# Router logits interleaved with the shared expert's units, one graph's norm moved into the last attention unit, and the first weight half run for two token tiles before the second

**Trace summary.** The page is one execution under the profiler, slowest core; times in us unless marked ns, Lnnn a source line. Parts: engine busy times, 40 slices in busy tenths (PEclk is TensorE's granted clock), DMA queues, the critical chain, the costliest instruction groups (busy, mean ns, idle before and its releaser), DMA issues.

```text
span 1235.3 us, 26120 instructions
## 1 busy us (share of the span) xinstructions
PE 1182.8 (96%) x7801; PEld 1086.5 (88%) x7802; DVE 800.9 (65%) x1688; ACT 578.3 (47%) x1310; POOL 663.2 (54%) x793
## 2 busy tenths in 40 slices
PE   4989999999999998999999989999999999999996
PEld 1978999898999998999998889999999999999896
DVE  5889799987988778308979254443555545454642
ACT  2567677576757677334333343322333333342431
POOL 3776567555555656245544645454555555555552
PEclk9989999998999989899999999999999999999998
DMA  6311121311221241611111264554665656665543
GB/s 199 107 38 44 35 63 53 97 51 36 70 74 39 67 182 44 213 18 21 24 18 18 48 200 96 140 146 79 147 150 140 157 140 157 146 151 145 144 77 59
DMA packets 50685, 118.35 MB, mean 96 GB/s; under 512 B 10800, under 2 KB 11824, under 8 KB 50608
## 3 DMA queue, kind: packets, MB, share of 16 engines
q0 software_dynamic: 18832, 43.26, 19.1%
q1 hardware_dynamic: 31776, 74.10, 17.8%
HBM read 85.23 MB, written 32.11 MB: 95 GB/s over the span
## 4 chain that ended last, share of the span: by engine, by line
PE 75%; DVE 11%; issue 5%; POOL 2%; ACT 2%; DMA 2%; DVEq 1%; ACTq 0%; SPq 0%; POOLq 0%
PE o_ps L1407 13%; PE o_ps L1588 8%; PE o_ps L1589 8%; PE o_ps L1590 8%; PE tr_ps L1392 7%; PE f_ps L1603 5%; PE f_ps L1605 5%; PE f_ps L1604 5%; DVE attention L1009 3%; PE f_ps L1613 2%; PE tr_ps L1575 2%; PE tr_ps L1588 1%; PE tr_ps L1589 1%; PE tr_ps L1590 1%; DMA out_rows<-t_sb,sidx 1%
## 5 line engine op out<-in xcount | busy, mean ns | idle before, releaser
L483 POOL TENSOR_SCALAR attention<-attention,mx 128x512 f32<-128x512 f32 x256 | 189.1, 742 | 170.1 <-DVE mx L1009 168.0
L1588 PE MATMUL o_ps<-split,xT_hi 128*128 (+1 forms) x720 | 241.8, 336 | 3.8 <-DVE xT_lo L1318 3.1
L1589 PE MATMUL o_ps<-split,xT_hi 128*128 (+1 forms) x720 | 233.8, 325 | 0.0
L1590 PE MATMUL o_ps<-split,xT_lo 128*128 (+1 forms) x720 | 232.6, 323 | 0.0
L631 POOL DMA_INDIRECT out_rows<-t_sb,sidx x72 | 121.1, 1682 | 168.7 <-DVE t_sb L1332 101.7
L694 ACT ACTIVATE attention<-tr_ps 128x512 f32<-128x512 f32 x256 | 153.1, 601 | 121.6 <-PE tr_ps L1392 119.9
L998 DVE SCALAR_TENSOR_TENSOR f_ps<-f_ps,scol,t_sb 128x512 f32<-128x512 f32 x256 | 180.7, 752 | 11.7 <-ACT f_ps L687 7.1
L1392 PE MATMUL tr_ps<-ident,attention 128*128 128x128 f32 x1024 | 163.4, 284 | 11.5 <-POOL attention L483 10.7
L1314 DVE TENSOR_TENSOR hid<-sg,o_ps 128x352 f32<-128x352 f32 x73 | 38.0, 520 | 188.1 <-ACT sg L845 187.7
L1407 PEld LDWEIGHTS o_ps<-feat_even,attention 128*128 128x128 f32 x1024 | 135.3, 203 | 11.5 <-issue 9.7
L1588 PEld LDWEIGHTS o_ps<-split,xT_hi 128*128 128x128 f32 x720 | 135.9, 189 | 7.7 <-issue 6.8
(11 more groups left out here) (251 smaller groups left out, 2204.6 us busy)
## 6 DMA issues: line engine op xcount, KB each, us to landing
w_stage<-in_experts SPq DMA_DIRECT2D x36, 704.0 KB, 5.6
t_sb<-t_rows SPq DMA_DIRECT2D x64, 256.0 KB, 3.2
w_stage<-in_experts SPq DMA_DIRECT2D x18, 768.0 KB, 6.6
x_sb<-in_x SPq DMA_DIRECT2D x4, 1024.0 KB, 7.0
out_rows<-x_sb SPq DMA_DIRECT2D x4, 1024.0 KB, 5.8
xn_rows<-x_sb SPq DMA_DIRECT2D x4, 1024.0 KB, 4.7
out_rows<-t_sb POOLq DMA_DIRECT2D x16, 256.0 KB, 4.0
out_rows<-t_sb,sidx POOLq DMA_INDIRECT x72, 4.8
```

The lines of the kernel that those rows point to most:

```text
L483: nc.gpsimd.tensor_scalar(ring[:, r % RING, :], ring[:, r % RING, :], -1.0, mx[:, r % RING:r % RING + 1], ALU.mult, ALU.add).then_inc(shif ...
L1588: nc.tensor.matmul(bank, xT_hi[:, i, k, :], hi, start=(k == 0), stop=False)
L1589: nc.tensor.matmul(bank, xT_hi[:, i, k, :], lo, start=False, stop=False)
L1590: last = nc.tensor.matmul(bank, xT_lo[:, i, k, :], hi, start=False, stop=(k == KC - 1))
```

**Starting point.**

| | before |
|---|---|
| median of 3 runs | 1237.05 us (1235.32 to 1238.05) |
| profiled execution, its own time | 1236.98 us |
| its span | 1235.3 us |
| mean granted TensorE clock | 0.982 of full speed |

**Task.**

```python
def _layernorm(x, axis=-1, eps=1e-05):
    m = jnp.mean(x, axis=axis, keepdims=True)
    v = jnp.var(x, axis=axis, keepdims=True)
    return (x - m) / jnp.sqrt(v + eps)
...
        def gat_layer(x, adj, W, a_self, a_neigh, b):
            feat = jnp.einsum('nf,hfo->hno', x, W)
            attn_self = jnp.einsum('hno,ho->hn', feat, a_self)
            attn_neigh = jnp.einsum('hno,ho->hn', feat, a_neigh)
            e = attn_self[:, :, None] + attn_neigh[:, None, :]
            e = jax.nn.leaky_relu(e, LRELU_ALPHA)
            e = e + MASK_VAL * (1.0 - adj)[None, :, :]
            alpha = jax.nn.softmax(e, axis=-1)
            out = jnp.einsum('hnm,hmo->hno', alpha, feat) + b[:, None, :]
            out = jnp.transpose(out, (1, 0, 2)).reshape(out.shape[1], -1)
            return jax.nn.elu(out)
...
        def _combine_weights(xt, gate_w):
            T = xt.shape[0]
            scores = jax.nn.softmax(xt @ gate_w.T, axis=-1)
            group_scores = scores.reshape(T, G, E // G).max(axis=-1)
            _, gidx = jax.lax.top_k(group_scores, TOPK_GROUP)
...
            w, eidx = jax.lax.top_k(masked, K)
...
        Bq, Sq, _ = x.shape
        xt = x.reshape(-1, H)
        cw = _combine_weights(xt, gate_w)
        out = jnp.zeros_like(xt)
        for e in range(E):
            a = _swiglu(xt @ expert_up_w[e].T)
            out = out + cw[:, e:e + 1] * (a @ expert_down_w[e].T)
        out = out + _swiglu(xt @ shared_up_w.T) @ shared_down_w.T
        return out.reshape(Bq, Sq, H)
    x = x + _L0_xattn_ref(ctx_512, _layernorm(x, axis=-1), ...)
    x = x + _L0_ffn_ref(_layernorm(x, axis=-1), ...)
```

**Change tried.** All logits now come from one function that TensorE calls behind the up product of the first eight shared units: two tiles in each (tiles 0 to 7 in units 0 to 3, one of graph 2 and one of graph 3 in each of units 4 to 7), and they stay in PSUM, in one bank, until VectorE reads them all for the softmax; the copies to `score` are gone. Graph 2's statistics and norm move from behind the last attention tile into the eighth unit (tiles 14 to 26 of 32), and its four transposes to tiles 25 to 31 of that unit. ScalarE copies graph 3's transposes through bank 0 of `f_ps`. The first four shared units change from (tile 0, half 0), (0, 1), (1, 0), (1, 1) to (0, 0), (1, 0), (0, 1), (1, 1); tile 1's down products use bank 1. ScalarE splits the first piece of the second half ahead of the last values of the attention and the second piece ahead of the first silu; GpSimd makes the low parts of the first two tiles after the last attention tiles.

```diff
--- before.py
+++ after.py
@@ -32,8 +32,7 @@
     TILES = NU * R
     TAIL = 24
     STEPS = (6, 10)
-    NORM_STEPS = NC + 1
-    EARLY, LATE = (0, 1), (2, 3)
+    EARLY, LAST = (0, 1, 2), 3
 
 
     T = G * N
@@ -240,23 +239,29 @@
         def mix_ps(h):
             return o_ps[:, h % 2, 0:NC * FEAT].rearrange("p (c o) -> p c o", c=NC)
 
-        NORM_IN = {4: 0, 7: 1}
+        NORM_IN = {4: (0,), 7: (1, 2)}
         first_step, end_step = [0] * (NU + 1), [0] * (NU + 1)
         norm_step = {}
         for u in range(NU + 1):
             first_step[u] = end_step[u - 1] if u else 0
-            if u - 1 in NORM_IN:
-                norm_step[NORM_IN[u - 1]] = first_step[u]
-                first_step[u] += NORM_STEPS
+            for g in NORM_IN.get(u - 1, ()):
+                norm_step[g] = first_step[u]
+                first_step[u] += NC
             end_step[u] = first_step[u] + (STEPS[UNITS[u][1]] if u < NU else 0)
         unit_of = {gl: u for u, gl in enumerate(UNITS)}
-        NORM_TURN_AT, NORM_LOGITS_AT = (1, 3, 5, 7), (9, 10)
+        NORM_TURN_AT = ((1, 3, 5, 7), (1, 3, 5, 7), (25, 27, 29, 31))
+        UNIT_ORDER = [(0, 0), (1, 0), (0, 1), (1, 1)] + [(t, v) for t in range(2, TT) for v in range(SH)]
+        LOGITS_AT = [tuple(range(2 * s, 2 * s + 2)) for s in range(NC)] + [(2 * NC + c, 3 * NC + c) for c in range(NC)]
         SPLIT_HIGH_AT, SPLIT_LOW_AT = 8, 16
         SHARED_X_AT = (23, 25)
         SPLIT_COLS = [(p, c, min(c + N, b)) for p, (a, b) in enumerate(PIECES) for c in range(a, b, N)]
         TERMS_AT, TURN_AT, TURNED_AT, TURNED_LOW = 12, 13, (1, 3, 5, 7), 6
         FEATURES_AT = ((16, 19, 22, 25), (17, 21, 25, 29))
         EVAC_LAG, BIAS_LAG = 2, 5
+
+        def down_bank(t):
+
+            return f_ps[:, 1 if t == 1 else 2, :]
 
         def up_bank(n, part):
 
...
@@ -574,8 +580,8 @@
                 n = (r - R * (NU - 1) - SPLIT_LOW_AT) // 2
                 if r % 2 == 0 and 0 <= n < len(SPLIT_COLS):
                     first_split_low(n)
-                if r in (TILES - 2, TILES - 1):
-                    shared_x_low(r - TILES + 2, r - TILES + 2)
+                if r in (TILES, TILES + 1):
+                    shared_x_low(r - TILES, r - TILES)
 
             def shared_gate(s):
 
@@ -732,15 +738,11 @@
             def copy_normal(g, at):
 
                 n = norm_step[g]
-                if at in NORM_TURN_AT:
-                    c = NORM_TURN_AT.index(at)
+                if at in NORM_TURN_AT[g]:
+                    c = NORM_TURN_AT[g].index(at)
                     act.wait_ge(prep_done, n + c + 1)
                     act.wait_ge(xn_out[g], 16)
                     nc.scalar.activation(tile_T(NC * g + c), prep_ps.rearrange("p (k q) -> p k q", k=KC), ACT.Copy).then_inc(prep_copied, 1)
-                if at == NORM_LOGITS_AT[-1]:
-                    act.wait_ge(prep_done, n + NORM_STEPS)
-                    nc.scalar.activation(score[:, NC * g:NC * (g + 1), :], prep_ps[:, 0:NC * E].rearrange("p (c e) -> p c e", c=NC),
-                                         ACT.Copy).then_inc(prep_copied, 1)
 
             def first_split(at):
 
@@ -814,10 +816,12 @@
                     w1_high_part((r - 10) // 2)
                 if 1 <= u < NU:
                     prepare(u, at)
-                if u - 1 in NORM_IN:
-                    copy_normal(NORM_IN[u - 1], at)
+                for g in NORM_IN.get(u - 1, ()):
+                    copy_normal(g, at)
                 if r % NC == 3 and (r + 5) // NC < TILES // NC:
                     slope_row((r + 5) // NC)
+                if r == TILES + NC - 1:
+                    second_split(0)
                 if r % NC == 3 and 0 <= (r - 7) // NC < TILES // NC:
                     value_step((r - 7) // NC)
                 if r % 8 == 4 and 0 <= (r - 12) // 8 < TILES // 8:
@@ -827,8 +831,6 @@
                 if r - R * (NU - 1) in SHARED_X_AT:
                     n = SHARED_X_AT.index(r - R * (NU - 1))
                     shared_x(n, n)
-                if r == TILES + NC - 1:
-                    second_split(0)
                 if r == 22:
                     act.wait_ge(var_done, 2)
                     nc.scalar.activation(rstd[:, NC:TT], rstd[:, NC:TT], ACT.Sqrt).then_inc(std_done, 1)
@@ -868,19 +870,19 @@
                 last.then_inc(hidT_ready, 1)
 
             def shared_sum(t):
-                act.wait_ge(down_done, SH * (t + 1))
+                act.wait_ge(down_done, UNIT_ORDER.index((t, 1)) + 1)
                 if t >= 2:
                     act.wait_ge(tile_out[t % 2], 16 * (t // 2))
-                nc.scalar.activation(y_sb[:, t % 2, :], f_ps[:, 2, :], ACT.Copy).then_inc(sum_copied, 1)
+                nc.scalar.activation(y_sb[:, t % 2, :], down_bank(t), ACT.Copy).then_inc(sum_copied, 1)
 
             def copy_late(n):
                 act.wait_ge(late_turned, n + 1)
-                act.wait_ge(xn_out[LATE[1]], 16)
-                nc.scalar.activation(tile_T(LATE[0] * NC + n), f_ps[:, 1, :].rearrange("p (k q) -> p k q", k=KC), ACT.Copy).then_inc(late_copied, 1)
-
+                act.wait_ge(xn_out[LAST], 16)
+                nc.scalar.activation(tile_T(LAST * NC + n), f_ps[:, 0, :].rearrange("p (k q) -> p k q", k=KC), ACT.Copy).then_inc(late_copied, 1)
+
+            second_split(1)
             act.wait_ge(x2_ready, G * HP - 1)
             shared_silu(0)
-            second_split(1)
             second_split(2)
             shared_silu(1)
             act.wait_ge(elu_done, TILES // 8)
@@ -890,13 +892,15 @@
                 t = s // 2
                 if s % 2 == 0 and t < TT - 1:
                     shared_x(t + 1, (t + 1) % 2)
+                if LATE_AT <= s < LATE_AT + NC:
+                    copy_late(s - LATE_AT)
                 shared_hidden(s - 1)
-                if LATE_AT <= s < LATE_AT + NC:
-                    copy_late(NC + s - LATE_AT)
                 if s == SOFTMAX_AT:
                     act.wait_ge(shift_done, 1)
                     nc.scalar.activation(score[:], score[:], ACT.Exp).then_inc(exp_done, 1)
-                if s % 2 == 1:
+                if s == 2 * SH:
+                    shared_sum(0)
+                if s % 2 == 1 and t >= 2:
                     shared_sum(t - 1)
 
             split_high(0, 0, SH)
@@ -1124,12 +1128,6 @@
                     inverse_deviation(NC, TT, 2).then_inc(inverse_ready, 1)
                 for g in EARLY:
                     normal_step(g, r - R * (unit_of[g, 1] + 1) - NORM_FROM)
-                if r == TILES - 1:
-                    for c in range(NC):
-                        normal_statistics(2, c)
-                    normal_deviation(2)
-                    for c in range(NC):
-                        normalize(2, c)
 
             steps = [0]
 
@@ -1156,26 +1154,18 @@
                                         split[:, 2 * WL + a:2 * WL + b].bitcast(f32), ALU.subtract).then_inc(lo_ready, 1)
 
             second_low(0)
-            for n in range(NC):
-                if n == 2:
-                    elu_step(TILES // 8 - 1)
-                dve.wait_ge(late_turned, n + 1)
-                if n == 0:
-                    dve.wait_ge(xn_out[LATE[0]], 16)
-                nc.vector.tensor_copy(tile_T(LATE[0] * NC + n), f_ps[:, n % 2, :].rearrange("p (k q) -> p k q", k=KC)).then_inc(late_copied, 1)
+            elu_step(TILES // 8 - 1)
             second_low(1)
             second_low(2)
             for c in range(NC):
-                normal_statistics(3, c)
-            normal_deviation(3)
+                normal_statistics(LAST, c)
+            normal_deviation(LAST)
             for c in range(NC):
-                normalize(3, c)
+                normalize(LAST, c)
 
             dve.wait_ge(moe_consts, MC)
             dve.wait_ge(late_logits, 1)
-            dve.wait_ge(prep_copied, first_step[NU])
-            after(step(nc.vector.tensor_copy(score[:, TT // 2:TT, :], f_ps[:, 3, 0:TT // 2 * E].rearrange("p (t e) -> p t e", e=E))))
-            logits = score[:]
+            logits = f_ps[:, 3, 0:TT * E].rearrange("p (t e) -> p t e", e=E)
             after(step(nc.vector.tensor_reduce(out=rmax[:], in_=logits, op=ALU.max, axis=AX.X)))
             nc.vector.tensor_tensor(score[:], logits, wide(rmax[:], E), ALU.subtract).then_inc(shift_done, 1)
             dve.wait_ge(exp_done, 1)
@@ -1471,32 +1461,17 @@
                     if k == KC - 1:
                         done.then_inc(prep_done, 1)
 
-            def logits(t, bank, n):
-                for k in range(KC):
-                    last = nc.tensor.matmul(f_ps[:, bank, n * E:(n + 1) * E], tile_T(t)[:, k, :], gate_sb[:, k, :],
-                                            start=(k == 0), stop=(k == KC - 1))
-                return last
-
             def normal(g, at):
 
                 n = norm_step[g]
-                if at in NORM_TURN_AT:
-                    c = NORM_TURN_AT.index(at)
+                if at in NORM_TURN_AT[g]:
```

(96 more changed lines are left out.)

**Predicted.** VectorE was taken to limit the attention, TensorE the shared and routed units behind; 0 + 4 + 7 - 1 = 10 us, with 2 us more for full clock, gave 1225 us, range 1218 to 1234.

**Effect.** Change in run time: -0.74%.

The changed kernel takes 1228.72 us (median of 13 runs, 1226.37 to 1233.84) against 1238.05 us of the kernel before in the same comparison: a ratio of 0.9926, interval 0.9911 to 0.9941, which is 9.2 us less. The profiled execution has a span of 1227.5 us against 1235.3 us.

What follows compares the result with a forecast made beforehand.

Steps and rivals of the forecast that it cites:

- Unit 4 gives 4 us: Attention unit 4: 2 x 1.69 us of logits and the slow stretch go, VectorE limits the rest; 4 us gained.
- Unit 7 comes out even: Attention unit 7: about 9 of VectorE's 11.2 us of waits go, graph 2's norm of about 10 us comes in; 0 net.
- the 10 us of the forecast: VectorE's time for graph 2's norm, about 10 us, standing between 476.5 and 486.6 us in the kernel before.
- The norm behind the attention is gone from the chain: Behind the attention: VectorE ends the attention about where it did, and the norm of about 10 us behind it is gone.
- Handover: Attention to shared units: second weight half split at 492 to 494 instead of 499.8 us, a second up product done; about 7 us net.
- 2 more for full clock: Handover: 2 us more if the second weight half's first product runs at full clock.
- the term against it: Shared units: eight tiles' logits more, counted as 2 x 1.69 = 3.4 us against the handover's gain.
- A wait of ScalarE for a store: New small stall: ScalarE waits for a store of the normalised rows before overwriting them; costs 1 us.
- The way to be slower: Logits in eight units each pull the clock down, 2.5 us eight times, 20 us, 1245 us; slower by over 0.2% had 0.06.

**Why the prediction was right in sign and range, and where its steps missed.**

**The main cause.** The kernel is 9.2 us faster mainly because eight tiles' router logits left the attention. With only those logits put back the kernel took 0.9986 of the time before instead of 0.9926, so they are worth 7.5 us; with only the logits moved, and the order of the first shared units and the norm left as before, it was 5.8 us faster than before. A second gain of about the same size, the order, is nearly taken back by a loss, the norm (both below); the intervals of the timed runs leave each of the three about 3 to 5 us either way, so their signs are shown and their ranking is not. The logits occupy TensorE for 6.8 us wherever they stand; in the attention they cost about twice that, since in both units the second of two groups of 1.69 us, 1.4 us apart, was followed by TensorE's lower clock. The chain of the kernel before in unit 4:

```profile
273.73 1.69 PE f_ps L1476 x16
275.43 0.93 PE o_ps L1407 x8
276.36 0.44 PE tr_ps L1392 x4
276.80 1.69 PE f_ps L1476 x16
278.50 1.35 PE o_ps L1407 x8
279.84 0.85 PE tr_ps L1392 x4
280.69 1.60 PE o_ps L1407 x8
```

In unit 4 that is 3.4 us of logits and, by a granted clock of 0.89 over 30 us, 3.3 us of slow mixes and transposes: together 6.7 us, and the trace has 6.8 us less from unit 3 to unit 6. In the shared units, one group of 1.69 us between full products, the granted clock is 1.00 from 480 to 560 us. That a run of narrow products can do it was shown by putting all eight tiles' logits in one block of the fourth shared unit: the clock fell inside the block, after 10 us without a gap at full clock, the block took 10.89 us instead of 6.8, and the kernel was 4.6 us slower than the changed one. Two groups of 1.69 us a short way apart, as in the attention, were not tried elsewhere.

**The second part, also a gain:** the first weight half for two tiles ahead of the second half. With the old order the changed kernel waited 4.66 us for the second half's split and took 0.9979 of the time before, so the order is worth 6.6 us.

**The third part is a loss:** graph 2's norm in unit 7. With it put back behind the attention the kernel took 0.9875 of the time before, 6.3 us less than the changed one. The three, as single undos, are 7.5 + 6.6 - 6.3 = 7.8 us against 9.2 measured, which agrees within the noise. They need not add up: without the new order TensorE waits 4.66 us for the second half with the norm in unit 7, and 9.19 us with the norm behind the attention. The small parts (ScalarE's and GpSimd's splits set earlier or later, the copies through another bank) were not undone by themselves.

Point by point:

- *Unit 4 gives 4 us* (logits and slow stretch gone, VectorE limiting the rest). Right mechanism, too small: 6.8 us. VectorE did not limit it: TensorE is busy for 30.00 of 30.00 us from 270 to 300 us before and after, while VectorE's busy time there rose from 20.9 to 27.4 us.
- *Unit 7 comes out even: 9 us of VectorE's waits go, 10 us of norm come.* The logits alone are worth 7.2 us there (56.4 to 49.2 us without logits and norm), the norm costs 9.5, and the unit got 2.3 us longer. So the norm's price was about right, and the waits were mis-sized: from 416 to 476 us VectorE's waits for mixes went from 11.2 to 5.1 us, 6.1 us less and not 9, and the clock fell again in the unit (0.54 from 450 to 460 us). Some of the norm's small operations take more than their work, as one shows: VectorE's shift on 128x4 numbers lasts 1.20 us, from 448.11 to 449.31, while GpSimd's subtraction runs from 448.02 to 449.28; the same kind of operation takes 0.17 us when GpSimd is idle. This is no price of unit 7 alone: behind the attention, in the kernel before, four such operations took 0.63, 0.64, 1.20 and 1.19 us, and they were in the 10 us of the forecast.

```profile
448.02 1.26 POOL L554 TENSOR_TENSOR split<-w_stage,split 128x512 fp32r<-128x512 f32 x1
448.11 1.20 DVE L1070 TENSOR_SCALAR newton<-newton 128x4 int32<-128x4 int32 x1
449.35 0.17 DVE L1071 TENSOR_SCALAR rstd<-newton 128x4 int32<-128x4 int32 x1
```

  The Trainium skill, page "GPSIMD Engine Reference", section "1. Specifications", says that GpSimd shares its SBUF interfaces with VectorE and that they contend when VectorE's instruction is in a two-port mode or has two SBUF inputs; the trace shows such a contention, 1.20 against 0.17 us. The held instruction has one input, so by that rule it would have to be in a two-port mode, which the trace does not show.
- *The norm behind the attention is gone from the chain, so moving it costs nothing.* This is the step that failed most: it put the norm's price behind the attention at all of its 10 us. The norm stood behind the last score, but the first shared product does not need it: with the norm put back there the product still starts 6.7 us behind the last score, against 7.2 us. The norm is then partly covered by the two first products, 3.9 us each, and what stays open is 5.6 us. In unit 7, where VectorE is busy for 9.3 to 9.8 us of each 10 from 440 to 470 us, nothing covers it: 49.2 us with the norm behind, 58.7 us with it inside.
- *Handover: 7 us net, and 2 more for full clock.* The splits came even earlier than forecast (the last low part of the second half starts at 487.25 us and takes 1.76 us, so it is ready at 489.0 us, against an estimate of 492 to 494), and TensorE's waits from 480 to 500 us, 4.8 us before, are gone. Full clock was worth more than the 2 us: in the kernel before the granted clock from 490 to 510 us is 0.74, which is about 5 us.

```profile
490.00:510.00 20.00, 17.08 (x92) 16.96 (x93) 14.54 (x32) 7.36 (x13) 4.23 (x5) 0.74 0.59 209
```

  But the term against it was mis-sized too: eight tiles' logits are four groups, 6.8 us, and not the two groups, 3.4 us, that the forecast took, which are one graph's four tiles. Measured from the first shared product to the last router entry: 3.7 us less, and 0.8 us less ahead of it.
- *A wait of ScalarE for a store, 1 us.* It is there, 1.3 us, and it ends at 470.8 us, before the first shared product at 478.6:

```profile
ACT x_sb L745 <- DMA xn_rows<-x_sb: 1.3, 1, 1.3
```

- *The way to be slower: logits pull the clock down in eight units.* They did not, at 1.69 us a unit. The kernel with all of them in one block shows that the fear had a real mechanism, and that it hangs on how the narrow products are grouped.

The sum was forecast at 12 us and measured at 9.2. In the two traces, which differ by 7.9 us from unit 3 on, unit 4 was 2.8 us better than forecast, unit 7 2.3 us worse, and the handover 4.5 us instead of 8; 1.1 us went in the rest of the kernel. So the time lay in the range partly by luck: what unit 7 and the handover missed, 5.8 us, is offset in part by what unit 4 gave beyond its forecast, 2.8 us.

Open: how much of unit 7's 9.5 us is VectorE's own time for the norm and how much comes back through TensorE's lower clock. By the granted clock, 0.54 from 450 to 460 us and 0.94 from 460 to 470, the second is an estimated 5.2 us at most. No run had the norm there at full clock.

**What to carry to other kernels.**

Price small products by what happens to the clock behind them, not only by their own time: read the granted clock and the length of a known product just after each group, and put narrow products in small groups between wide ones. Before moving a block of VectorE's work off the chain, ask what bounds the place it goes to: behind a stage it may be covered by independent products, inside a stage that the same engine bounds it is paid in full. And when a shared resource comes ready late (here the second weight half), run the part that is ready for two tiles first.

**What the runs showed of the hardware that was not expected.**

- TensorE's clock fell from 2.4 to 1.2 GHz twice in the attention of the kernel before while TensorE's rows read busy without a gap, each time behind 16-column products: 30.00 of 30.00 us from 270 to 300 us at a granted 0.89, and 10.00 of 10.00 us from 440 to 450 us at 0.98 and from 450 to 460 us at 0.51. The Trainium skill, "TensorE: Matmul & The Clock Gate", section "What's actually happening", says that the gate follows how busy TensorE has been; the runs agree for the falls behind waits (with the norm's small operations spread over five tiles, TensorE was busy for 7.65 of 10 us as the clock fell) and add that back-to-back products of 16 columns did not hold the clock: 64 of them took 10.89 us instead of 6.8.
- How long the lower clock lasts differs between executions of the same instructions: in unit 7, 460 to 470 us, the changed kernel has a granted clock of 0.94 and the kernel with the logits in one block later on, whose program is the same up to there, 0.50; its unit 7 is 1.6 us longer. The stretch in the changed kernel, then in the one-block kernel:

```profile
460.00:470.00 10.00, 9.04 (x80) 8.94 (x80) 9.47 (x21) 6.96 (x16) 7.54 (x9) 0.94 0.28 106
```

```profile
460.00:470.00 10.00, 10.00 (x51) 10.00 (x51) 8.29 (x17) 5.80 (x13) 7.55 (x9) 0.50 0.29 107
```

- A VectorE operation on four numbers a partition lasted 3.75 us with the norm put back behind the attention, while GpSimd ran three operations back to back, and ended with the third:

```profile
463.27 3.75 DVE L1069 TENSOR_SCALAR newton<-mv 128x4 f32<-128x4 f32 x1
463.28 1.27 POOL L554 TENSOR_TENSOR split<-w_stage,split 128x512 fp32r<-128x512 f32 x1
464.51 2.49 POOL L561 TENSOR_TENSOR xT_lo<-x_sb,xT_hi 128x512 fp32r<-128x512 f32 x2
```
